# Another order of the pieces of an attention strip on TensorE, ScalarE and VectorE

## The edit

The order of a strip changes on three engines, and one semaphore (pta) is added. On TensorE the probability transposes of strip n-1 come right behind the scores of n, then tokens, outputs, queries and keys, the projection of n-2, and values; before, the projection came right behind the scores, and the outputs behind queries and keys. The transposes of the third head (bank 7) now wait for VectorE to have read the projection of strip n-3, and the other two for neither; the projection waits for the read of the one before it. On ScalarE the probability copies come ahead of the token copies, and the exponentials ahead of the queries; the copy of the first two heads waits for their transposes alone. On VectorE a strip is biased, less_max, pooled (n-3), norm, project_out (n-2); before it was norm (n-1), biased, project_out (n-2), less_max, pooled (n-2).

```diff
--- before.py
+++ after.py
@@ -206,7 +206,7 @@
 
         LN = "mean cen sq var vs std rec nt1 nt2 rstd "
         la = phase("la", "sum " + LN)
-        at = phase("at", "xa xs t1 xt q qs k kb v vs s sx mx sub exp ls rl pr pt pts o os y yb")
+        at = phase("at", "xa xs t1 xt q qs k kb v vs s sx mx sub exp ls rl pr pta pt pts o os y yb")
         ga = phase("ga", "pz part csum cmax avgp avg maxt max h1 h1r h2 h2r z zb e e1 g gbc gp gate")
         fa = phase("fa", "gm ga t xt h h16 hr hq y y16 yb x")
         fb = phase("fb", "t xt h h16 hr hq y y16 yb x")
@@ -942,22 +942,24 @@
                 n0 = i * NW
                 nc.vector.memset(pmaxs[:, :, :], -3.0e38).then_inc(ga["pz"], 1)
                 v.wait_ge(ga["pz"], i + 2)
-                biased(n0, 0)
-                less_max(n0)
-                norm(n0)
-                biased(n0 + 1, 1)
-                less_max(n0 + 1)
-                with v.Fori(2, NW) as t:
-                    norm(n0 + t - 1)
+
+                def strip(t, back=3):
                     biased(n0 + t, t)
-                    project_out(n0 + t - 2, t - 2)
                     less_max(n0 + t)
-                    pooled(n0 + t - 2, t - 2)
-                norm(n0 + NW - 1)
-                project_out(n0 + NW - 2, NW - 2)
-                pooled(n0 + NW - 2, NW - 2)
-                project_out(n0 + NW - 1, NW - 1)
-                pooled(n0 + NW - 1, NW - 1)
+                    if back > 2:
+                        pooled(n0 + t - 3, t - 3)
+                    norm(n0 + t)
+                    if back > 1:
+                        project_out(n0 + t - 2, t - 2)
+
+                for t in range(3):
+                    strip(t, back=t)
+                with v.Fori(3, NW) as t:
+                    strip(t)
+                pooled(n0 + NW - 3, NW - 3)
+                for t in (NW - 2, NW - 1):
+                    project_out(n0 + t, t)
+                    pooled(n0 + t, t)
                 gate_steps(i)
 
             def evac(i, k):
@@ -1200,9 +1202,10 @@
                 nc.scalar.activation(pr[:, :, 0:TOK], sx[:, :, :, :].rearrange("p h j k -> p (h j) k"), ACT.Exp).then_inc(at["exp"], 1)
 
             def probs(n):
-                a.wait_ge(at["pt"], n + 2)
+                a.wait_ge(at["pta"], n + 2)
                 a.wait_ge(at["o"], n + 1)
                 copy(pT[:, 0:2, :, :].rearrange("p h j q -> p h (j q)"), ps[:, 2:4, :])
+                a.wait_ge(at["pt"], n + 2)
                 copy(pT[:, 2, :, :].rearrange("p j q -> p (j q)"), ps[:, 7, :]).then_inc(at["pts"], 1)
 
             def outputs(n, t):
@@ -1217,14 +1220,13 @@
 
             def attend(n, t, par, first=False, last=False):
 
-                if not last:
-                    tokens(n + 1)
                 if not first:
                     probs(n - 1)
                 if not last:
-                    queries(n + 1)
+                    tokens(n + 1)
                 exps(n)
                 if not last:
+                    queries(n + 1)
                     keys(n + 1)
                 if not first:
                     outputs(n - 1, t - 1)
@@ -1462,11 +1464,14 @@
                                    start=True, stop=True)
                 i.then_inc(at["s"], 1)
 
-            def probs(n):
+            def probs(n, early=False):
                 p.wait_ge(at["pr"], n + 2)
                 p.wait_ge(at["os"], n + 1)
-                p.wait_ge(at["yb"], n + 1)
                 for h, b in enumerate((2, 3, 7)):
+                    if b == 7:
+                        i.then_inc(at["pta"], 1)
+                        if not early:
+                            p.wait_ge(at["yb"], n)
                     for x in range(NP // 2):
                         i = nc.tensor.transpose(ps[:, b, x * 128:(x + 1) * 128],
                                                 pr[:, h * NP + 2 * x:h * NP + 2 * x + 2, :]
@@ -1488,24 +1493,24 @@
 
             def project(n):
                 p.wait_ge(at["os"], n + 2)
+                p.wait_ge(at["yb"], n + 1)
                 for c in range(WS):
                     i = mm(ps[0:H, 7, c * C:(c + 1) * C], oT[:, c, :], wout[:, :], start=True, stop=True)
                 i.then_inc(at["y"], 1)
 
-            def attend(n, par, first=False, second=False, last=False):
-
+            def attend(n, par, first=False, second=False, third=False, last=False):
 
                 scores(n)
-                if not first and not second:
-                    project(n - 2)
+                if not first:
+                    probs(n - 1, early=second or third)
                 if not last:
                     tokens(n + 1)
                 if not first:
-                    probs(n - 1)
+                    outputs(n - 1, 1 - par)
                 if not last:
                     queries_keys(n + 1)
-                if not first:
-                    outputs(n - 1, 1 - par)
+                if not first and not second:
+                    project(n - 2)
                 if not last:
                     values(n + 1)
 
@@ -1708,14 +1713,14 @@
                 values(n0)
                 attend(n0, 0, first=True)
                 attend(n0 + 1, 1, second=True)
+                attend(n0 + 2, 0, third=True)
                 with p.Fori(0, NW // 2 - 2) as t:
-                    attend(n0 + 2 * t + 2, 0)
                     attend(n0 + 2 * t + 3, 1)
-                attend(n0 + NW - 2, 0)
+                    attend(n0 + 2 * t + 4, 0)
                 attend(n0 + NW - 1, 1, last=True)
-                project(n0 + NW - 2)
                 probs(n0 + NW - 1)
                 outputs(n0 + NW - 1, 1)
+                project(n0 + NW - 2)
                 project(n0 + NW - 1)
                 gates(i)
 
```

## The computation

```python
xs = jnp.roll(x, (-DISP, -DISP), axis=(1, 2))
q, k, v = jnp.split(xs @ w_qkv, 3, axis=-1)
...
dots = jnp.einsum('bhwid,bhwjd->bhwij', q, k) * SCALE
dots = dots + pos_emb[_REL[..., 0], _REL[..., 1]]
dots = dots.at[:, :, -nw_w:].add(_UL)
dots = dots.at[:, :, nw_w - 1::nw_w].add(_LR)
attn = jax.nn.softmax(dots, axis=-1)
out = jnp.einsum('bhwij,bhwjd->bhwid', attn, v)
...
out = out @ w_out + b_out
out = jnp.roll(out, (DISP, DISP), axis=(1, 2))
avg = out.mean(axis=(1, 2))
mx = out.max(axis=(1, 2))
```

## Baseline

| what | value |
|---|---|
| median of 3 runs | 5231.43 us (5220.37 to 5233.57) |
| the profiled execution's own time | 5235.99 us |
| its span in the trace | 5234.1 us |
| PE (TensorE matmul) busy | 4568.9 us, 87% |
| PEld (weight load) busy | 2915.8 us, 56% |
| DVE (VectorE) busy | 3584.2 us, 68% |
| ACT (ScalarE) busy | 3169.1 us, 61% |
| POOL (GpSimd) busy | 636.6 us, 12% |
| chain that ended last | PE 69%, issue 13%, DVE 9%, ACT 6% |
| mean granted TensorE clock | 0.899 of full speed |

### One profiled run, no edit

How to read it: one execution, slowest core, us unless ns; L and a number is a source line. 1 busy time by engine, 2 the same in 40 slices (tenths; PEclk the granted TensorE clock), 3 DMA queues, 4 the chain that set the end, 5 groups by cost and what they waited for, 6 DMA issues and landing times.

```text
span 5234.1 us, 145931 instructions
## 1 busy us (share of the span) xinstructions
PE 4568.9 (87%) x51384; PEld 2915.8 (56%) x51384; DVE 3584.2 (68%) x6691; ACT 3169.1 (61%) x5870; POOL 636.6 (12%) x928
## 2 busy tenths in 40 slices
PE   3836899987998889988899879998799888999997
PEld 2725645665556755566455765566555665556554
DVE  4777766675776767767677677767677676775555
ACT  2534567555774657746676457755577565774774
POOL 4101100010101100011000110002000110010003
PEclk9856899977998889989899889997799988999997
DMA  2000000000000000000000000000000100000000
GB/s 52 1 0 1 1 1 0 19 1 1 8 7 24 1 4 7 7 23 1 5 7 8 20 1 6 7 12 15 1 7 7 24 1 3 7 8 4 8 8 21
DMA packets 29298, 43.61 MB, mean 8 GB/s; under 512 B 10760, under 2 KB 24904, under 8 KB 29064
## 3 DMA queue, kind: packets, MB, share of 16 engines
q1 hardware_dynamic: 24752, 40.37, 3.1%
q10 hardware_dynamic: 2744, 0.01, 0.0%
q0 software_dynamic: 1568, 0.03, 0.0%
HBM read 21.10 MB, written 19.27 MB: 8 GB/s over the span
## 4 chain that ended last, share of the span: by engine, by line
PE 69%; issue 13%; DVE 9%; ACT 6%; DVEq 1%; ACTq 1%; DMA 1%; POOL 1%; POOLq 0%; SPq 0%
PE ps L1545 8%; PE ps L1547 8%; PE ps L1536 7%; PE ps L1556 6%; PE ps L1559 5%; PE ps L1471 5%; PE ps L1575 4%; PE ps L1461 3%; PE ps L1568 3%; PE ps L1492 3%; PE ps L1688 3%; ACT scratch L1163 3%; PE ps L1426 2%; PE ps L665 2%; PE ps L1686 2%
## 5 line engine op out<-in xcount | busy, mean ns | idle before, releaser
L920 DVE COPY us<-ps 128x448 f32<-128x448 f32 x448 | 279.8, 625 | 505.6 <-PE ps L1536 456.9
L1163 ACT ACTIVATE gs<-ps 128x448 f32<-128x448 f32 x448 | 243.7, 544 | 572.7 <-PE ps L1559 565.6
L1163 ACT ACTIVATE scratch<-ps 128x512 f32<-128x512 f32 (+3 forms) x512 | 401.8, 812 | 258.1 <-PE ps L1471 246.4
L1255 ACT ACTIVATE hs<-ps 128x448 f32<-128x448 f32 x896 | 439.5, 547 | 85.1 <-PE ps L1545 80.3
L1545 PE MATMUL ps<-us,c_w 49*128 49x448 f32 x1792 | 465.7, 597 | 19.5 <-DVE us L920 19.5
L1536 PE MATMUL ps<-upT_s,ysl 112*128 112x224 f32 x1792 | 440.1, 369 | 34.0 <-POOL ysl L752 30.2
L1547 PE MATMUL ps<-us,c_w 128*128 128x448 f32 x896 | 465.3, 601 | 0.0
L1556 PE MATMUL ps<-hs,c_w2q 128*64 128x448 f32 x1792 | 436.3, 565 | 0.0
L1559 PE MATMUL ps<-he,c_w2q 128*64 128x448 f32 x1792 | 412.9, 539 | 0.0
L752 POOL COPY ysl<-arena 112x192 f32 (+1 forms) x448 | 156.4, 349 | 2067.7 <-PE ps L1536 2067.7
L1536 PEld LDWEIGHTS ps<-upT_s,ysl 112*128 112x128 f32 x1792 | 333.6, 195 | 126.6 <-issue 119.7
(11 more groups left out here) (177 smaller groups left out, 9686.0 us busy)
## 6 DMA issues: line engine op xcount, KB each, us to landing
out<-ostage SPq DMA_DIRECT2D x91, 144.0 KB
xi<-in_x SPq DMA_DIRECT2D x24, 504.0 KB
xi<-in_x SPq DMA_DIRECT2D x8, 450.0 KB
out<-ostage SPq DMA_DIRECT2D x91, 19.5 KB
xi<-in_x SPq DMA_DIRECT2D x24, 68.2 KB
out<-xb SPq DMA_DIRECT2D x3, 504.0 KB
out<-ostage SPq DMA_DIRECT2D x91, 4.5 KB
arena<-in_pos ACTq DMA_DIRECT2D x49, 0.2 KB
```

What stands on the lines that cost most here:

```text
L1163: return nc.scalar.activation(dst, src, ACT.Copy)
L1255: nc.scalar.activation(hs[:, par, k // 2, :], ps[:, 1 + k, 0:PW], ACT.Square)\
```

## A guess before measuring

The prediction took VectorE's turn of 9.96 us, with 1.02 us queued on ScalarE, to bound full-clock attention strips, and TensorE's work the low-clock ones. Gains of 77 and 13 us gave 5231 - 90 = 5141 us, 8 times in 10 between 5085 and 5205.

## On the chip

New time over old: 0.9611, so faster.

The kernel after takes 5025.82 us (median of 4 runs, 5016.88 to 5030.81); the kernel before, 5229.41 us, also in 4 runs. The ratio is 0.9611, with a 95% interval of 0.9592 to 0.9630: 3.9% faster.

What follows compares the result with a forecast made beforehand.

Steps and rivals of the forecast that it cites:

- the exponentials' queue: Attention strips, ScalarE: exponentials wait 1.02 us of each 9.96 us turn behind copies of probabilities and queries.
- the running maximum would move into that wait: Attention strips, VectorE: the running maximum moves into its 1.84 us wait for the exponentials; the amount of work stays.
- which ring sets the turn: Attention strips: VectorE's turn about 9.0 us, TensorE's ring estimated at 9.3 us, so 0.8 us off a turn, not 1.0.
- this term: Attention strips not at the low clock: about 12 per image, 96 in all, gain 0.8 us each, 77 us.
- The 32 strips at the low clock: Attention strips at low clock: bound more by TensorE's work, which stays; 0.4 us gained each, 13 us.
- The way to the other side: Low-clock strips: TensorE's ring 1.5 us longer, full-clock strips gain nothing, 5280 us; slower by over 0.3% had chance 0.07.

Runs made afterwards that it cites:

- another order that idles 1.77 us in one piece: Kernel before, with the exponentials ahead of the queries on ScalarE and the outputs ahead of queries and keys on TensorE: 5521.74 us, ratio 1.0539.

## Looking back

### Why the prediction was wrong in its size

The forecast was 5141 us; the kernel took 5025.82 us. The gain was 204 us (5229.41 to 5025.82) where 90 were forecast.

**The main cause of the measured outcome** is two things of nearly equal size in the 128 attention strips, which together went from 1312.3 to 1087.9 us between the first and the last exponential of each image. First, a turn at full TensorE clock got 0.92 us shorter (9.91 to 8.99 us), 110 us in 120 turns, since the exponentials no longer queue on ScalarE. With only that move made in the kernel before (exponentials ahead of queries) the full-clock turn went from 9.91 to 9.49 us, as the exponentials still stood behind the copies of the transposed probabilities, which end earlier only with TensorE's new order; with only that move undone in the kernel after, it went back to 9.92 us. Second, TensorE's clock no longer falls to 1.2 GHz within these phases: 58 falls before, 0 after, and turns touched by the low clock went from 65 to 7, worth 115 us together with the stalls below. The parts of the change don't add up: the exponentials' move alone took 27 us off, all the rest without it 60 us, and both together 204 us.

**Right: the exponentials' queue.** The prediction took 1.02 us of each turn for a queue on ScalarE (copies of probabilities, then queries) and forecast that the exponentials would start with the end of the subtraction. They do: ScalarE now waits 0.93 us for the subtraction, and VectorE's wait for the exponentials is 0.30 us instead of 1.84. The forecast that the running maximum would move into that wait was wrong. It stood behind the subtraction already in the kernel before:

```profile
1148.67 0.50 DVE L858 TENSOR_TENSOR scratch<-scratch,xb 112x336 f32<-112x336 f32 x1
```

In the new order it takes 1.05 instead of 0.50 us there. So the wait got about 1.5 us shorter, of which about 1.0 us, the queue, came off the turn, and the rest went into the longer maximum.

**Slightly off: which ring sets the turn.** The prediction put the chain of VectorE's work that closes a turn (its ring) at 9.0 us and TensorE's at 9.3 us, and so took 0.8 us off each turn. The turn is 8.97 us in the middle of an image: VectorE's ring sets it, and the estimate for TensorE's was too high. 77 us had been forecast for this term, from 96 strips; in 120 turns it was 110 us.

**The step that failed: "The 32 strips at the low clock are bound more by TensorE's work, which stays; I give them 0.4 us each, 13 us."** The low clock was taken as a given of the start of an image. But for the first turn it was an effect of the old order, and not only there: 65 of 120 turns had been touched by it. Turns 1 to 5 of an image went from 12.08 to 9.27 us, 112 us in all 40, and turns 6 to 14, where about every third one had been touched as well, from 10.23 to 8.97 us. For turns 6 to 14, where some 25 of the 115 us lie, filler shows that the falls come from TensorE's idle time: in the kernel after with the outputs moved right before the values, TensorE idles 1.1 to 1.5 us in one piece each turn; the clock fell 48 times in turns 6 to 14 and they took 12.37 us. With products nobody reads put into that piece, the falls there went to 0 and the turns to 10.25 us, and the whole kernel from 1.0144 to 0.9942 of the kernel before, though it did more work. In the kernel before, the same kind of filler cut the falls in turns 6 to 14 from 26 to 4, and the exponentials' move alone, which shortens the idle time, cut them from 26 to 0. The new order does this without extra work: the outputs stand in the wait for the token copy, TensorE no longer waits for VectorE's read of the projection (63 waits of over 0.6 us before, none after), and the idle time of TensorE in a full-clock turn goes from 1.57 to 0.71 us (medians, worked out from the timelines). The Trainium skill, "TensorE: Matmul & The Clock Gate", section "A second HAM failure mode: psum-queue depth-cycling", describes frequent short idles between groups of matrix products that make the clock go to and fro; by this rule the trace agrees, with 58 falls before and none after.

**Not seen at all: the stalls.** In turns 2 to 4 of the kernel before, and in some last ones, TensorE stood still for 0.7 to 2.3 us with nothing to wait for: 26 times, 37 us together. The other 90 of the 115 us lie in turns 1 to 5 and the last ones, where these stalls are. They occur where an image's code runs for the first time: with one more strip written out ahead of the loop there were 33, and turn 5 was slow too. Each ends 1.2 to 1.6 us after a 16 KB packet of the instruction queue has come in, so by this timing TensorE stood still for late code; no run changed its arrival alone. The kernel after has no stall, with as many such packets. Which part of its order removes them stays open. That outputs, values and scores run back to back was one idea; with these three back to back in the kernel after there was one stall, so it isn't that by itself. That the third strip is now written out isn't it either, since that alone made the kernel 0.36% slower. With ScalarE's order put back there were still none, so it lies in the order of TensorE and VectorE, and neither was put back alone. With filler in TensorE's wait there were 29 again. How much of the low clock in turns 2 to 4 is due to the stalls, and how much to the other idle time, wasn't separated; with the stalls gone by another order that idles 1.77 us in one piece, these turns were still at 14 to 15 us.

**The way to the other side** (projection and queries behind the token copy lengthen TensorE's ring at the low clock, 5280 us) didn't come about in this form: with the clock up from the second turn of an image on, that state hardly occurs.

**Given back:** 18 of the 224 us, in the phases between two attentions, where the clock came back to full later after the strips' end (0.61 against 0.50 granted in the first stretches compared). That was read from the two traces and not tested.

### What to carry to other kernels

A low granted clock in a stretch is not a boundary condition: look at what TensorE did before it fell, and price an order also by the idle pieces it leaves or fills, since here the low clock and the stalls together were worth as much as the shorter critical chain. When a piece of work with no hurry (here the outputs of the strip behind) can stand in a wait of TensorE, put it there; filler that computes nothing is a good test for it, and not a good kernel: it also brought 29 stalls. A wait of TensorE with no releaser is worth a look at the instruction packets just before its end. And when two engines share a ring, ask which instruction the full one waits for, and let nothing stand ahead of that in the other's queue.

### What was not expected of the hardware

- A kernel got about 105 us faster by added TensorE work alone (1.0144 to 0.9942 of the kernel before), by the clock.
- Stalls of TensorE of 0.6 to 2.9 us in code that runs for the first time in an image, in some orders and not in others, with the same code size within a few instructions. The Trainium skill, "Runtime: NRT & Kernel Launch", section "Instruction fetch mechanics", says that code is fetched ahead in sequence and that this is mostly hidden, but that a taken branch breaks it. Here the trace differs in part: with three strips written out ahead of the loop, the first stall of each image was already in written-out code. All 143 stalls end 1.2 to 1.6 us after the end of a 16 KB instruction packet. Why the code is late in some orders and not in others is not shown.
- The filler products took nearly twice what had been worked out from the queries' products (2.15 us for three of 128x384).
- VectorE's running maximum and GpSimd's subtraction of the mean, which now run at the same time, slow each other: the first takes 0.96 us in the mean of the stretch where it took 0.63, the second 1.41 us in the median where it took 0.75. It costs nothing, as VectorE waits for the exponentials then. The Trainium skill, "SBUF — State Buffer", section "Who interferes with whom", says that a VectorE instruction with two SBUF inputs contends with a GpSimd one that reads SBUF; the trace agrees. The lines of GpSimd's instruction, before and then after (duration in ns: shortest, median, longest):

```profile
L741 POOL TENSOR_TENSOR xa<-xi,ln_m x128: 748/752/1992, 72.9 to 4326.4; 112x336 f32 x128
```

```profile
L741 POOL TENSOR_TENSOR xa<-xi,ln_m x128: 747/1409/1993, 72.4 to 4125.2; 112x336 f32 x128
```
